# Causal attention on one core: one pass of weighing for all eight query tiles, with the division moved behind it

### What does this kernel compute?

```python
qkv = inputs @ W_qkv
q, k, v = jnp.split(qkv, 3, axis=-1)
...
score = jnp.einsum('bihd,bjhd->bijh', q, k) / D ** 0.5
mask = jnp.tril(jnp.ones((l, l), dtype=score.dtype))[None, :, :, None]
masked_score = score * mask + 1e+30 * (mask - 1.0)
wmat = jax.nn.softmax(masked_score, axis=2)
out = jnp.einsum('bijh,bjhd->bihd', wmat, v).reshape(b, l, H * D)
return out @ W_out
```

### What was edited?

One weighing a pair, in the next step, takes all eight query tiles, with up to 256 columns a matmul in place of 128: 256 matmuls a pair in place of 384. The turned tiles lie in two buffers in turn, in ascending order of the tiles in one and descending in the other. The probabilities are no longer multiplied. The reciprocals of a whole pair are computed once, copied by GpSimd over 64 columns for each head, turned by eight TensorE transposes into two PSUM banks, copied out by ScalarE, and multiplied onto the weighed result by GpSimd. Three of four low halves are computed by GpSimd from copies that ScalarE makes (`whole`). VectorE's transposes of tiles 4 to 7 become two instructions each. Queries and keys have one buffer in place of two, and the order of the projections changes.

```diff
-        turned = [sb("turned0", [P, 2, 4, 4, 4, 32]),
-                  x2r[:, :, :].rearrange("p t n -> p (t n)")[:, 0:8192]
-                  .rearrange("p (h k b t j) -> p h k b t j", h=2, k=LT, b=4, t=4)]
+
+
+        both = [x2r[:, :, :].rearrange("p t n -> p (t n)")[:, 0:8192], sb("turned", [P, 8192])]
+        near = [x[:, 0:6144].rearrange("p (t k b j) -> p t k b j", t=12, k=4, b=4) for x in both]
+        far = [x[:, 6144:8192].rearrange("p (t k b j) -> p t k b j", t=4, k=4, b=4) for x in both]
         nmax = sb("nmax", [P, LT, 2])
         sums = sb("sums", [P, LT, 2])
         inv = sb("inv", [P, LT, 2])
-        ob = sb("ob", [P, 2, 512])
+
+        ob = sb("ob", [P, LT, P])
+        rb = g_in["xin"][:, :, :].rearrange("p t n -> p (t n)")
+        ident = sb("ident", [P, P])
+        whole = sb("whole", [P, 2, 512])
...
-        BANK = (0, 1, 2, 3, 0, 1)
+        V0, Q0, K0, V1, K1, Q1 = range(6)
+        BANK = {V0: 2, Q0: 1, K0: 0, V1: 3, K1: 0, Q1: 1}
...
-            def shares(n, t):
-                for h in range(2):
-                    if h == 0:
-                        pool.wait_ge(inv_ready, 8 * n + t + 1)
-                        pool.sem_inc(passed, 1)
-                    at = prob[:, h, PROB_AT[t]:PROB_AT[t] + (t + 1) * P]
-                    pool.tensor_scalar(at, at, inv[:, t, h:h + 1], None, ALU.mult).then_inc(pn_ready, 1)
-
-            def batch(b, last):
+            def low(k, u):
+                high_part, low_part = (kh, kl) if u == K1 else (qh, ql)
+                cols = slice((u // K1) * 512, (u // K1 + 1) * 512)
+                pool.wait_ge(whole_ready, 3 * k + (Q0, K1, Q1).index(u) + 1)
+                pool.sem_inc(passed, 1)
+                pool.tensor_tensor(low_part[:, cols], whole[:, int(u == Q1)], high_part[:, cols].bitcast(F32),
+                                   ALU.subtract).then_inc(lo_ready, 1)
+
+            def reciprocals(n, par):
+
+                pool.wait_ge(inv_ready, n + 1)
+                wait(pool, o_out[1 - par], 8 * n + 8 if par == 1 else 64 * n)
+                pool.sem_inc(passed, 1)
+                pool.tensor_copy(ob[:, :, :].rearrange("p t (h d) -> p (t h) d", h=2),
+                                 inv[:, :, :].rearrange("p t h -> p (t h)").unsqueeze(2)
+                                 .to_broadcast([P, 2 * LT, D])).then_inc(rec_ready, 1)
+
+            def shares(n):
+                pool.wait_ge(put_ready, 2 * n + 2)
+                pool.sem_inc(passed, 1)
+                at = ob[:, :, :].rearrange("p t i -> p (t i)")
+                pool.tensor_tensor(at, at, rb, ALU.mult).then_inc(ob_ready, 1)
+
+            def batch(b, first, last):
                 step.start((2 * PAIRS + 2) * b)
                 for n8 in range(PAIRS):
                     n = b * PAIRS + n8
                     par = (n8 + 1) % 2
-                    for t in range(LT):
-                        shares(n, t)
-                        if last and n8 == PAIRS - 1:
-                            continue
+                    if not (first and n8 == 0):
+                        reciprocals(n - 1, par)
+                    low(n, K1)
+                    low(n, Q1)
+                    if not (last and n8 == PAIRS - 1):
 
                         new_batch = n8 == PAIRS - 1
-                        if t == 1:
-                            pool.wait_ge(w_in[par], 128 * b + 32 * ((n8 + 1) // 2 + 1))
-                            pool.sem_inc(passed, 1)
-                        if t == 1 or t == 2:
-                            split_w(par, 2 - t, None if new_batch else split)
-                        if new_batch and (t == 3 or t == 4):
-                            split_x(b + 1, t - 3, 4 * n + 2 * (t - 3) + 2)
-
...
+                    if not (first and n8 == 0):
+                        shares(n - 1)
+                    if not (last and n8 == PAIRS - 1):
+                        low(n + 1, Q0)
...
-            def weigh(n, par, c, tiles):
+            def spread(n, par, last=False):
+                pe.wait_ge(rec_ready, n + 1)
+                if last:
+
+                    pe.wait_ge(put_ready, 2 * n)
+                else:
+
+                    pe.wait_ge(v_ready, 2 * n + 4)
+                for at in range(LT):
+                    t = at if par == 0 else LT - 1 - at
+                    mm = pe.transpose(O[:, 2 + at // 4, (at % 4) * P:(at % 4 + 1) * P],
+                                      ob[:, t], ident[:, :])
+                    if at % 4 == 3:
+                        mm.then_inc(r_ready, 1)
+
+            def weigh(n, par, tiles):
 
                 for k in tiles:
-                    first = max(k - 4 * c, 0)
                     for q in range(4):
                         for a in range(4):
                             rows = slice(32 * a, 32 * a + 32)
                             for h in range(2):
-                                mm = pe.matmul(O[h * D:(h + 1) * D, a, first * 32:P],
+                                x, first, n_at = (near, 0, 8) if k < 4 else (far, 4, 4)
+                                if par == 0:
+                                    at, cols = slice(k - first, n_at), slice(k * 32, 256)
+                                else:
+                                    at, cols = slice(4 - first, 12 - k - first), slice(0, (8 - k) * 32)
+                                mm = pe.matmul(O[h * D:(h + 1) * D, a, cols],
                                                vrep[rows, par, q, k, h * D:(h + 1) * D],
-                                               turned[c][rows, h, k, q, first:, :].rearrange("p t j -> p (t j)"),
-                                               start=(k == 0 and q == 0), stop=(k == 4 * c + 3 and q == 3))
-                if tiles[-1] == 4 * c + 3:
+                                               x[h][rows, at, k % 4, q, :],
+                                               start=(k == 0 and q == 0), stop=(k == 7 and q == 3))
+                if tiles[-1] == LT - 1:
                     mm.then_inc(o_ready, 1)
 
...
+                before = (lambda *tiles: None) if first else (lambda *tiles: weigh(n - 1, 1 - par, tiles))
                 if first:
                     pe.wait_ge(split0, 4)
                 project(n, par, K1)
+                if not first:
+                    spread(n - 1, 1 - par)
                 project(n, par, Q1)
-                scores(n, par, 2)
-                scores(n, par, 3)
+                scores(n, 2)
+                scores(n, 3)
                 if not first:
                     pe.wait_ge(x_ready, 16 * n)
-
-                    pe.wait_ge(v_ready, 2 * n + 2)
-                    pe.wait_ge(lo_ready, 4 * n + 4)
-                    weigh(n - 1, 1 - par, 1, range(0, 4))
-                scores(n, par, 4)
-                if not first:
-                    weigh(n - 1, 1 - par, 1, range(4, 8))
-                scores(n, par, 5)
-                pe.wait_ge(x_ready, 16 * n + 8)
-                pe.wait_ge(v_in, 256 * n + 256)
-                if first:
-                    pe.wait_ge(v_ready, 2)
-                    pe.wait_ge(lo_ready, 4)
-                else:
-                    pe.wait_ge(ob_ready, 2 * n)
-                weigh(n, par, 0, range(0, 4))
-                scores(n, par, 6)
+                    pe.wait_ge(v_in, 256 * n)
+
+                    pe.wait_ge(whole_ready, 3 * n + 3)
+                    pe.wait_ge(rb_ready, 2 * n)
+                before(0)
+                scores(n, 4)
+                before(1, 2)
+                scores(n, 5)
+                before(3, 4, 5, 6, 7)
+                scores(n, 6)
                 if not last:
-                    pe.wait_ge(ob_ready, 2 * n + 1)
+                    if not first:
+                        pe.wait_ge(put_ready, 2 * n)
+                    else:
+                        pe.wait_ge(whole_ready, 3)
+                        pe.wait_ge(v_ready, 2)
                     pe.wait_ge(split, 2 * n + 1)
+                    project(n + 1, 1 - par, V0)
+                    project(n + 1, 1 - par, Q0)
+                scores(n, 7)
+                if not last:
+                    pe.wait_ge(split, 2 * n + 2)
                     project(n + 1, 1 - par, K0)
-                    pe.wait_ge(split, 2 * n + 2)
-                    project(n + 1, 1 - par, Q0)
-                scores(n, par, 7)
-                if not last:
-                    project(n + 1, 1 - par, V0)
                     project(n + 1, 1 - par, V1)
-                    scores(n + 1, 1 - par, 0)
-                    scores(n + 1, 1 - par, 1)
+                    scores(n + 1, 0)
+                    scores(n + 1, 1)
 
...
+            def high(k, u):
+                act.wait_ge(pr_ready, 6 * k + u + 1)
+                cols = slice((u // K1) * 512, (u // K1 + 1) * 512)
+                high_part = kh if u in (K0, K1) else qh
+                scale = 1.0 if u in (K0, K1) else D ** -0.5
```

(240 more changed lines are left out.)

42 lines of the change are left out of this document (24 added, 18 removed).

### Where does the old version spend its time?

How to read it: one execution, slowest core, us unless ns; L and a number is a source line. 1 busy time by engine, 2 the same in 40 slices (tenths; PEclk the granted TensorE clock), 3 DMA queues, 4 the chain that set the end, 5 groups by cost and what they waited for, 6 DMA issues and landing times. The chain is left out here.

```text
span 2240.7 us, 77446 instructions
## 1 busy us (share of the span) xinstructions
PE 1786.9 (80%) x33034; PEld 1406.7 (63%) x33035; DVE 1247.8 (56%) x2375; ACT 745.9 (33%) x1615; POOL 1259.7 (56%) x1098
## 2 busy tenths in 40 slices
PE   6778777877777787777777876799989960999997
PEld 5666666666666666666666665577766640577775
DVE  4656565665565566565656656377655650355554
ACT  3333433433333343343334333033433330122221
POOL 4676677676668666767766766234443426133332
PEclk8889898999998899998988988799999985999999
DMA  7322332242233223223322323111112016501110
GB/s 224 94 65 66 76 101 62 62 101 62 61 91 87 62 61 92 71 62 92 85 67 63 96 54 101 53 48 48 48 51 90 1 65 249 186 29 30 33 33 16
DMA packets 98828, 170.13 MB, mean 76 GB/s; under 512 B 13736, under 2 KB 58103, under 8 KB 98264
## 3 DMA queue, kind: packets, MB, share of 16 engines
q1 hardware_dynamic: 92952, 146.36, 23.8%
q0 software_dynamic: 5280, 13.80, 1.9%
q10 hardware_dynamic: 288, 5.24, 0.5%
HBM read 67.68 MB, written 31.49 MB: 44 GB/s over the span
## 5 line engine op out<-in xcount | busy, mean ns | idle before, releaser
L239 POOL TENSOR_SCALAR prob<-prob,inv 128x640 f32<-128x640 f32 (+7 forms) x512 | 876.0, 1724 | 430.9 <-DVE inv L476 430.9
L411 ACT ACTIVATE prob<-S,nmax 128x640 f32<-128x640 f32 (+7 forms) x512 | 374.8, 738 | 579.8 <-DVE nmax L471 579.8
L471 DVE TENSOR_REDUCE nmax<-S 128x1 f32<-128x640 f32 (+7 forms) x512 | 359.7, 743 | 326.8 <-PE S L317 326.5
L330 PE MATMUL O<-x2r,vrep 32*64 32x128 f32 x16384 | 298.0, 291 | 204.2 <-issue 103.7
L330 PEld LDWEIGHTS O<-x2r,vrep 32*64 32x64 f32 x16384 | 270.9, 149 | 228.5 <-issue 120.2
L483 DVE STREAM_TRANSPOSE x2r<-prob 128x640 f32<-128x640 f32 (+3 forms) x256 | 259.0, 1031 | 125.0 <-POOL prob L239 125.0
L483 DVE STREAM_TRANSPOSE turned<-prob 128x128 f32<-128x128 f32 (+3 forms) x256 | 126.3, 505 | 121.2 <-POOL prob L239 120.9
L330 PE MATMUL O<-turned,vrep 32*64 32x128 f32 (+2 forms) x8192 | 138.7, 277 | 62.9 <-issue 62.3
L312 PE MATMUL S<-kh,ql 64*128 64x512 f32 (+2 forms) x768 | 171.3, 442 | 17.3 <-ACT prob L411 15.8
L330 PEld LDWEIGHTS O<-turned,vrep 32*64 32x64 f32 x8192 | 127.4, 150 | 75.6 <-issue 74.2
L293 PE MATMUL O<-ot,wh 128*128 128x512 f32 x512 | 167.1, 409 | 0.0
(11 more groups left out here) (156 smaller groups left out, 2601.1 us busy)
## 6 DMA issues: line engine op xcount, KB each, us to landing
vrep<-v SPq DMA_DIRECT2D x512, 128.0 KB
attention_t<-ob SPq DMA_DIRECT2D x64, 256.0 KB, 2.3
ot<-attention_t SPq DMA_DIRECT2D x8, 2048.0 KB, 8.2
w<-in_ffn_W SPq DMA_DIRECT2D x16, 1024.0 KB, 9.7
wraw<-in_attn_W_qkv SPq DMA_DIRECT2D x64, 192.0 KB, 3.6
sorted_rows<-zero SPq DMA_DIRECT2D x1, 5148.0 KB, 18.8
x2r<-sorted_rows POOLq DMA_DIRECT2D x39, 132.0 KB, 2.4
xf<-in_xT SPq DMA_DIRECT2D x8, 512.0 KB, 5.2
```

The costliest lines, as they stand in the source:

```text
L239: pool.tensor_scalar(at, at, inv[:, t, h:h + 1], None, ALU.mult).then_inc(pn_ready, 1)
L330: mm = pe.matmul(O[h * D:(h + 1) * D, a, first * 32:P], vrep[rows, par, q, k, h * D:(h + 1) * D], turned[c][rows, h, k, q, first:, :].rear ...
L411: act.activation(prob[:, h, PROB_AT[t]:PROB_AT[t] + (t + 1) * P], S[h][:, base:base + (t + 1) * P], ACT.Exp, bias=nmax[:, t, h:h + 1], acc ...
L471: dve.tensor_reduce(nmax[:, t, h:h + 1], S[h][:, base:base + (t + 1) * P], AX.X, ALU.max, negate=True).then_inc(max_ready, 1)
```

### How fast was the old version?

| | |
|---|---|
| median of three runs | 2257.88 us (2252.25 to 2261.18) |
| the profiled execution's own time | 2242.33 us |
| its span in the trace | 2240.7 us |
| busy TensorE / VectorE / ScalarE / GpSimd | 80% / 56% / 33% / 56% |
| instructions | 77446 |
| GpSimd, multiplication of the probabilities (line 239) | 512 instructions, 876.0 us |
| ScalarE, exponentials (line 411) | 512 instructions, 374.8 us |
| mean granted TensorE clock | 0.907 |

### What was expected?

TensorE was taken to set the pace in self-attention: 6.1 us a pair saved, less 1 to 2 us of transposes and 0.5 us of waits, about 4.2 us times 32 pairs, 134 us. So 2258 becomes 2124 us, range 2060 to 2190.

### What happened to the run time?

New time over old: 0.9228, so faster.

The kernel after the change takes 2082.69 us (median of 4 runs, 2075.73 to 2084.32), against 2255.07 us before in the same comparison: ratio 0.9228, 95% interval 0.9195 to 0.9261, some 172 us less.

The account below looks back on a forecast made before the run.

Parts of the forecast that it names:

- paid by the instruction: Self-attention weighing: a block of 256 records took 6.13 us, 24 ns a record, three blocks about 18.4 us a pair.
- a third fewer records: Weighing: 512 records a pair in place of 768 take 12.3 us, 6.1 us a pair less.
- blocks go by the number of instructions and not by their columns: Weighing bursts: 16.5 ns a record at 32 to 128 columns, 15.8 ns at full width.
- wider matmuls would not take the gain back: Weighing: the new mean of 144 columns needs about 18 ns a record, below the 24 ns.
- Pool's multiplication lay mostly beside TensorE: Between exponential and transposition: multiplying all probabilities leaves that way, mostly beside TensorE; no size given.
- The moved division: TensorE: eight added 128x128 transposes cost 1 to 2 us a pair, at about 0.12 us a record.
- the new waits: Scores from the fifth tile on wait for the exponential of the one before: 0.5 us a pair.
- The low halves: Low halves given to Pool: said to lie mostly beside TensorE; no size given.
- all the rest: Self-attention: transposes of 1 to 2 us and new waits of 0.5 us a pair, 62 us in all.

### Why was the prediction right, and which of its terms were not?

**The main cause is the number of weighing matmuls.** The prediction read the weighing as paid by the instruction: a block of 256 records (the trace has two for each of these fp32 matmuls) took 6.13 us with its gap, 24 ns a record, and a third fewer records should save 6.1 us a pair, 196 us in all. The new kernel with its weighing matmuls cut in two again (376 a pair in place of 256, all else kept) took 2256.25 us, 0.9969 of the time before: 120 matmuls a pair are worth 167 us, 5.2 us a pair, and 128 in proportion 178 us. Busy time of weighing and its idle time on issue, by recorded matmul:

| kernel | busy + issue, us | records | ns a record |
|---|---|---|---|
| before | 436.7 + 166.0 | 24576 | 24.5 |
| before, without the multiplication | 405.3 + 214.4 | 24576 | 25.2 |
| after, matmuls cut in two | 396.5 + 166.2 | 24064 | 23.4 |
| after | 320.8 + 75.4 | 16384 | 24.2 |
| after, a quarter of the columns left out | 263.3 + 78.9 | 16384 | 20.9 |

With all columns weighed, the cost is 23.4 to 25.2 ns a record from a mean width of 96 to one of 144 columns, as forecast. But that it stays so near 24 ns is in part luck, since its two parts moved against each other: from before to after, busy time rose from 17.8 to 19.6 ns a record and idle time on issue fell from 6.8 to 4.6 ns; with the matmuls cut in two they were 16.5 and 6.9 ns. Nor do wide matmuls go by their number alone: in bursts of the new kernel (records without a gap between them) 64 records of 160 columns took 1.13 us (600.65 to 601.78), 17.7 ns each, and 48 of 256 columns took 1.29 us (635.18 to 636.47), 26.9 ns each. The reading that blocks go by the number of instructions and not by their columns came from records of at most 128 columns, and it does not hold beyond them.

**That wider matmuls would not take the gain back was right, with a condition.** The prediction compared the 18 ns that the new mean width needs in a burst with the 24 ns a record costs anyway. With a quarter of the columns left out and the number of matmuls kept, the kernel took 0.9238 of the time before, no less than the 0.9228 of the full one. The weighing's busy time did fall by 57 us, but scores then waited 87.2 us for exponentials in place of 52.0 us: the row maxima and exponentials stand close behind TensorE.

**That Pool's multiplication lay mostly beside TensorE was wrong.** The old kernel without it took 0.9697 of its time, 68 us less. The multiplication stood between exponential and transposition, the transposition stood ahead of the low halves in VectorE's queue, and TensorE waited 88.2 us for those before weighing; without it, 4.4 us. The prediction saw that wait's name, a low half on VectorE, and gave it no price.

**The moved division and the new waits were sized too small.** The prediction took 1 to 2 us a pair, 32 to 64 us, for the eight transposes that turn the reciprocals, and half a microsecond a pair for new waits on exponentials. The transposes were busy for 1.4 us a pair, as forecast, and show as 50 us with their wait; but leaving out the whole moved division makes the new kernel 79 us faster (0.8880 against 0.9228). Some 20 us of the rest shows as scores and value projections that are busy for less without it; why they are is not shown. Scores wait 36 us longer for exponentials than before, where 16 us were allowed, and leaving the division out does not shorten that wait.

**The low halves mattered through their place in a queue.** The prediction left them out of its sum. In the new kernel, given back to VectorE in the old places, they cost 85 us: a transposition that TensorE needs stood behind a low half that waited 4.13 us for ScalarE, and scores waited 46.3 us in all for the keys' low half. Put behind that transposition and ahead of the last row maxima, where VectorE sat idle, they cost 25 us.

**The sum came out by luck in part.** The forecast was 196 us from fewer matmuls less 62 us for all the rest: 134 us. The runs give about 178 us from fewer matmuls, and the measured 172 us leave some 6 us for the rest. The parts of that rest hang together and do not add up one by one, but large terms that the prediction missed stand in it in both directions: a gain without a price (the multiplication's hold on VectorE's queue) against costs that were too small (the moved division, the waits on exponentials) or were left out (projections that are busy for 47 us more).

**What stays open is what the idle time on issue is.** It goes with the number of matmuls, but not with it alone: 166.0 us before and 166.2 us with the matmuls cut in two, 75.4 us after, yet 214.4 us in the old kernel without the multiplication, which has as many as before. In the old kernel bursts of 128 records with their 128 weight loads, or of about twice that, are followed by gaps of some 2 us:

```profile
644.11 1.88 PE L330 MATMUL O<-turned,vrep 32*64 32x128 f32 x128 [0.85 <-issue]
648.12 1.36 PE L330 MATMUL O<-turned,vrep 32*64 32x64 f32 x108 [2.14 <-issue]
```

The instruction queue moved 4.39 MB in 268 packets before, the same in the new kernel with the matmuls cut in two, and 3.38 MB in 206 in the new kernel: 16.4 KB each. The Trainium skill's page "Runtime: NRT & Kernel Launch", section "Instruction fetch mechanics", says that engines refill their instructions in 16 KiB blocks of 256 instructions, and that crossing a block is mostly hidden. The packet size and the spacing of the gaps agree with the first. If the gaps are that refill, it is not hidden here; no run separated it from another cause, nor the cost of a matmul from that of its weight load, so the supply of instructions is the likely reason, argued and not shown.

### What carries over to other kernels?

When small matmuls run side by side in several places of the array, look at the time a block takes against its number of instructions and its widths; where narrow and wider blocks take the same time, use the same columns in fewer, wider matmuls, and expect the burst to go by its columns once they are wide (here 160 and 256). A wait that is named after one instruction can belong to something far ahead of it in the same in-order queue: look at what that queue stood behind before giving the wait a price. Work that is moved off one engine is to be priced at its new place as a whole (copies, transposes, evictions and the waits of those in their queues), since here that cost 79 us, where the removal had given 68 us.

### What was not expected of the hardware?

Within a burst, matmuls of different places of the array start far closer than the 24 ns a record costs: in the new kernel 64 records of 128 columns took 0.88 us (601.78 to 602.66), 13.8 ns each. The Trainium skill's page "TensorE: Matmul & The Clock Gate", section "Wait — 56ns, not 53.3ns?", gives a floor of about 25 ns from start to start however few the columns. The bursts in this trace do not agree with that as a limit on matmuls in different places; only the mean over bursts and gaps, 20.9 to 25.2 ns, is near it.

The projections became slower although they are the same instructions: the 16 records of a value projection took 2.43 us behind the weighing, and 1.95 us later in the same step. The busy times by stretch (stretch, length, TensorE, weight loads, VectorE, ScalarE, GpSimd, granted clock, DMA share, GB/s) show what went with it:

```profile
609.00:613.00 4.00, 3.23 (x56) 2.59 (x55) 1.69 (x4) 1.08 (x2) 2.29 (x2) 0.50 0.02 4
613.00:616.00 3.00, 3.00 (x24) 2.73 (x23) 2.50 (x3) 1.37 (x3) 1.36 (x1) 0.80 0.21 85
616.00:620.00 4.00, 4.00 (x27) 2.78 (x26) 2.49 (x5) 2.30 (x5) 1.28 (x1) 1.00 0.17 68
```

Behind the weighing's last, narrow matmuls, with idle gaps of 2.80 and 1.97 us on issue, the granted clock stood at 0.50, its level of 1.2 GHz, and the first projection began before it rose to 1.00 (2.4 GHz). It is not the price of the wider matmuls: with the matmuls cut in two again the value projections were busy for 155.4 us in all, against 153.7 us in the new kernel and 124.9 us before. What that run shares with the new kernel is the new order, in which a value projection comes behind the weighing and the scores of one tile.
